# Two-stage attention and FP4 feed-forward kernel: grid passes interleaved with the next job's small operations, turns later in the slot, products two tasks ahead, attention division on ScalarE

### Which function is being tuned?

```python
def fp4_quant_dequant(x):                      # blocks of 16 along the last dim
    xb = x.reshape(shape[:-1] + (shape[-1] // 16, 16))
    scale = jnp.maximum(jnp.max(jnp.abs(xb), axis=-1, keepdims=True) / 6.0, 1e-12)
    xn = xb / scale
    idx = jnp.searchsorted(_MID, jnp.abs(xn))  # grid 0 .5 1 1.5 2 3 4 6
    return (_GRID[idx] * jnp.sign(xn) * scale).reshape(shape)

xn = _layernorm(x)                             # x: (16, 2048, 1024) f32
# attention (linear, 16 heads of 64)
q, k, v = elu(xn @ Wq.T) + 1, elu(xn @ Wk.T) + 1, xn @ Wv.T
attn = (q @ (k.T v)) / maximum(q @ k.sum, 1e-6)
local = width-3 convolution of xn along the sequence
s = (attn + local) @ Wp.T + bp
# feed-forward, every operand through fp4_quant_dequant
h = silu(xq @ wgate.T) * (xq @ wup.T)          # 1024 -> 2816
g = silu(hq @ wdown.T)                         # 2816 -> 1024
out = x + s * g
```

### What does the change do?

In stage 2, VectorE's front and back become one `step`: the first grid pass of the job before runs between the block maximum and the scale of this job, the second between the scale and the reciprocal. Of the attention only the maximum and the reciprocal of the sums stay on VectorE, as part of a step; the multiplication moves to ScalarE (`divide`), as one activation for each head (16 of 128x64 a tile, where VectorE had three operations). ScalarE takes the absolute values of x after the next gate, and divides after the absolute value of h. TensorE does both halves of `project` before it turns the next x. In stage 1, VectorE's moments and front are interleaved in the same way, the grid passes stand on either side of `leave`, fronts run three tasks ahead, GpSimd's products two tasks ahead and behind the output, ScalarE normalises before it copies turned tiles out, and TensorE turns x after the first unit of a slot (before: ahead of it) and weights after the second (before: after the first).

```diff
 # gpsimd1
+                product(LEAD + 1)
                 for s in range(NSLOT):
...
-                        e.wait_ge(wback, w + 1)
-                        if w + 1 < NW:
-                            product(w + 1)
                         output(w)
+                        if w + 2 < NW:
+                            product(w + 2)
 # vector1, the loop over slots
                 for s in range(NSLOT):
-                    g, sp = divmod(s, 12)
-                    w = task_of(s)
+                    w, i = task_of(s), tile_of(s)
                     if w is not None:
-                        back(w)
+                        grid_up(w)
                     if tile_of(s - 1) is not None:
                         shift(tile_of(s - 1))
                     if s:
-                        leave(s - 1)
-                    if w is not None and w + 2 < NW:
-                        front(w + 2)
-                    if tile_of(s) is not None:
-                        moments(tile_of(s))
-                leave(NSLOT - 1)
+                        leave(s - 1, 0)
+                    if w is not None:
+                        grid_down(w)
+                    if s:
+                        leave(s - 1, 1)
+                    front(w + 3 if w is not None and w + 3 < NW else None, i)
+                leave(NSLOT - 1, 0)
+                leave(NSLOT - 1, 1)
 # scalar1, the loop over slots
-                    if tile_of(s - 2) is not None:
-                        evac_x(tile_of(s - 2))
-                    if task_of(s - 1) is not None:
-                        evac_w(task_of(s - 1))
                     w = task_of(s)
                     if tile_of(s - 1) is not None:
                         norm(tile_of(s - 1))
+                    if tile_of(s - 2) is not None:
+                        evac_x(tile_of(s - 2))
                     if w is not None and w + 1 < NW:
                         absolute(w + 1)
+                    if task_of(s - 1) is not None:
+                        evac_w(task_of(s - 1))
 # tensor1
-                    if tile_of(s - 2) is not None:
-                        turn(("x", tile_of(s - 2)))
                     for u, kind, a, b in units_of(s):
...
-                        if u % 2 == 0 and task_of(s - 1) is not None:
+                        if u % 2 == 0 and tile_of(s - 2) is not None:
+                            turn(("x", tile_of(s - 2)))
+                        if u % 2 and task_of(s - 1) is not None:
                             turn(("w", task_of(s - 1)))
 # vector2
+            def attend_max(j, r):
+                p0, m = AR[r]
+                e.wait_ge(at_mm, 3 * j + r + 1)
+                e.tensor_scalar(rden[:, p0:p0 + m, :], pair(0, m)[:, :, 128:130], 1e-6, None,
+                                ALU.max).then_inc(rmax, 1)
+
+            def attend_divide(j, r):
+                p0, m = AR[r]
+                e.wait_ge(rmax, 3 * j + r + 1)
+                e.reciprocal(rden[:, p0:p0 + m, :], rden[:, p0:p0 + m, :]).then_inc(rden_up, 1)
...
+            def step(n, b=None, rest=None):
...
+                e.tensor_reduce(bsc2[:, n % 4, 0:nb], blk3, AX.X, ALU.max,
+                                apply_absolute_value=True).then_inc(most, 1)
+                if b is not None:
+                    grid_up(b)
+                e.wait_ge(most, n + 1)
+                e.tensor_scalar(bsc2[:, n % 4, 0:nb], bsc2[:, n % 4, 0:nb], 1.0 / 6.0, 1e-12,
+                                ALU.mult, ALU.max).then_inc(scaled, 1)
+                if b is not None:
+                    grid_down(b)
+                e.wait_ge(scaled, n + 1)
+                e.reciprocal(brs2[:, n % 2, 0:nb], bsc2[:, n % 4, 0:nb]).then_inc(recip, 1)
+                if rest is not None:
+                    attend_max(*rest)
+                e.wait_ge(recip, n + 1)
                 e.tensor_tensor(blk3, blk3, brs2[:, n % 2, 0:nb].unsqueeze(2).broadcast_to([P, nb, 16]),
                                 ALU.mult).then_inc(prod, 1)
+                if rest is not None:
+                    attend_divide(*rest)
...
                 for k in range(NSEG):
                     n = job["h", j, k]
-                    front(n)
-                    if k == 1 and j:
-                        attend(j - 1, 2)
-                    if k or j:
-                        back(n - 1)
+                    rest = {5: (j, 0), 0: (j - 1, 1), 1: (j - 1, 2)}.get(k)
+                    step(n, n - 1 if j or k else None, rest if j or k == 5 else None)
                     if k in (1, 2) and j + 1 < NT:
-                        front(n + 1)
-                        back(n)
-                    if k == 0 and j:
-                        attend(j - 1, 1)
+                        step(n + 1, n)
...
-                    if k == 5:
-                        attend(j, 0)
 # scalar2
+            def divide(j, r):
...
+                e.wait_ge(rden_up, 3 * j + r + 1)
...
+                for p in range(m):
+                    for h in range(2):
+                        c = (p0 + p) * P + HD * h
+                        act = e.activation(att[:, c:c + HD], pair(0, m)[:, p, HD * h:HD * h + HD], AF.Copy,
+                                           scale=rden[:, p0 + p, h:h + 1])
+                act.then_inc(at_up, 1)
...
                     gate(j, k)
+                    if k in (2, 3) and j + 1 < NT:
+                        absolute(job["x", j + 1, k - 2])
...
+                    absolute(job["h", j, k])
+                    if k < 2 and j:
+                        divide(j - 1, k + 1)
+                    if k == 5:
+                        divide(j, 0)
                     if k == 4 and j + 1 < NT:
                         evac_x(j + 1)
-                    absolute(job["h", j, k])
...
-                    if k in (1, 2) and j + 1 < NT:
-                        absolute(job["x", j + 1, k - 1])
 # tensor2
                 if j:
                     project(j - 1, 0)
+                    project(j - 1, 1)
                 if j + 1 < NT:
                     turn_x(j + 1)
-                if j:
-                    project(j - 1, 1)
```

More of the change, by code:

```diff
@@ L181, in build_program @@
             kvacc = sm1("kvacc")
+            parts = sm1("parts")
+            aggr = sm1("aggr")
+            wmost = sm1("wmost")
+            wscaled = sm1("wscaled")
+            wraised = sm1("wraised")
             wfront = sm1("wfront")
@@ L193, in build_program @@
             kvz = sm1("kvz")
-            v_seq = sm1("v_seq1")
             ev_of = {"x": x_ev, "w": w_ev}
@@ L364, in vector1, with part @@
             def vector1(e):
-                s_ = Signal(v_seq)
-                def moments(i):
+                def part(i):
                     e.wait_ge(x_in[i % 2], 16 * (i // 2 + 1))
@@ L371, in moments, with gather, variance @@
                     for h in range(2):
[L372 to L375, removed]
+                        e.bn_stats(bn[:, i % 2, h, :], x_sb[:, i % 2, 512 * h:512 * h + 512]
+                                   ).then_inc(parts, 1)
+                def gather(i):
+                    e.wait_ge(parts, 2 * i + 2)
+                    e.bn_aggr(mv[:, i % 2, :], bn[:, i % 2].rearrange("p a b -> p (a b)")
+                              ).then_inc(aggr, 1)
+                def variance(i):
+                    e.wait_ge(aggr, i + 1)
                     e.tensor_scalar(mv[:, i % 2, 1:2], mv[:, i % 2, 1:2], EPS, None,
@@ L382, in shift, with front, grid_up @@
                                            ALU.mult, ALU.mult).then_inc(xst, 1)
[L384 to L397, removed]
+                def front(w, i=None):
+                    if i is not None:
+                        part(i)
+                    if w is not None:
+                        sw = tasks[w][3]
+                        nb = sw // 16
+                        e.wait_ge(w_in[w % 4], 16 * (w // 4 + 1))
+                        e.tensor_reduce(bsc[:, w % 4, 0:nb],
+                                        ws[:, w % 4, 0:sw].rearrange("p (b k) -> p b k", k=16),
+                                        AX.X, ALU.max, apply_absolute_value=True).then_inc(wmost, 1)
+                    if i is not None:
+                        gather(i)
+                    if w is not None:
+                        e.wait_ge(wmost, w + 1)
+                        e.tensor_scalar(bsc[:, w % 4, 0:nb], bsc[:, w % 4, 0:nb], 1.0 / 6.0, 1e-12,
+                                        ALU.mult, ALU.max).then_inc(wscaled, 1)
+                    if i is not None:
+                        variance(i)
+                    if w is not None:
+                        e.wait_ge(wscaled, w + 1)
+                        if w >= 2:
+                            e.wait_ge(wy, w - 1)
+                        e.reciprocal(brs[:, w % 2, 0:nb], bsc[:, w % 4, 0:nb]).then_inc(wfront, 1)
+                def grid_up(w):
                     sw = tasks[w][3]
@@ L400, in back, with grid_down, leave @@
                     e.wait_ge(wabs, w + 1)
```

(83 more changed lines are left out.)

### What does the profiler show before the change?

How to read it: one execution, slowest core, us unless ns; L and a number is a source line. 1 busy time by engine, 2 the same in 40 slices (tenths; PEclk the granted TensorE clock), 3 DMA queues, 4 the chain that set the end, 5 groups by cost and what they waited for, 6 DMA issues and landing times.

```text
span 1970.8 us, 33673 instructions; the slowest of 8 cores (1960.8 to 1970.8 us)
## 1 busy us (share of the span) xinstructions
PE 1692.0 (86%) x9837; PEld 852.2 (43%) x10016; DVE 1532.3 (78%) x2712; ACT 791.3 (40%) x1202; POOL 643.5 (33%) x522
## 2 busy tenths in 40 slices
PE   1688888888893699899998999889999899998998
PEld 1333343433441344444444444444444444444444
DVE  7588898888972788787887778887787877887874
ACT  3355555555551233333333333333333333333332
POOL 6345455555542122232222222223222232222322
PEclk9899899999997799999999999999999999999999
DMA  9644444344327011121111211111111112111211
GB/s 206 154 117 144 135 140 133 122 150 149 101 80 199 28 47 49 44 71 53 44 49 44 68 56 44 49 44 60 60 49 48 45 59 64 45 49 44 69 45 38
DMA packets 147764, 157.51 MB, mean 80 GB/s; under 512 B 95617, under 2 KB 116097, under 8 KB 147330
## 3 DMA queue, kind: packets, MB, share of 16 engines
q1 hardware_dynamic: 140162, 146.95, 24.6%
q0 software_dynamic: 7424, 8.40, 2.9%
HBM read 124.40 MB, written 39.32 MB: 83 GB/s over the span
## 4 chain that ended last, share of the span: by engine, by line
DVE 27%; PE 24%; issue 11%; POOL 2%; SPq 2%; DMA 2%; ACT 1%; DVEq 1%; ACTq 0%; POOLq 0%
PE psG L1029 6%; PE psH L1035 6%; DVE bsc L858 6%; PE psD L1074 5%; PE psD L1119 4%; DVE hs L873 4%; DVE hs L852 3%; DVE bsc L861 3%; DVE brs L864 3%; DVE xf L873 2%; DVE hs L875 2%; SPq L769 2%; POOL xq L804 2%; DVE hs L866 1%; DVE xf L875 1%
## 5 line engine op out<-in xcount | busy, mean ns | idle before, releaser
L804 POOL TENSOR_TENSOR hq<-hs,bsc 128x512 bf16<-128x512 f32 x192 | 189.1, 985 | 782.0 <-DVE hs L875 767.1
L1029 PE MATMUL psG<-wgT,xqT 128*128 128x512 bf16 (+1 forms) x1472 | 333.3, 365 | 7.0 <-ACT hs L962 2.2
L1035 PE MATMUL psH<-wuT,xqT 128*128 128x512 bf16 (+1 forms) x1505 | 335.6, 362 | 1.6
L1074 PE MATMUL psD<-wdT,hqT 128*128 128x512 bf16 x1375 | 324.0, 380 | 1.8
L954 ACT ACTIVATE zz<-hs 128x512 bf16<-128x512 f32 x192 | 114.0, 594 | 386.8 <-DVE hs L866 386.7
L1035 PEld LDWEIGHTS psH<-wuT,xqT 128*128 128x128 bf16 x1536 | 151.0, 98 | 155.4 <-issue 1.9
L1029 PEld LDWEIGHTS psG<-wgT,xqT 128*128 128x128 bf16 x1536 | 150.2, 100 | 156.4 <-issue 14.2
L852 DVE TENSOR_TENSOR hs<-hs,psH 128x512 f32<-128x512 f32 x192 | 123.2, 642 | 109.5 <-PE psH L1035 78.8
L309 POOL TENSOR_TENSOR ws<-ws,brs 128x1024 f32<-128x1024 f32 (+1 forms) x68 | 131.2, 1930 | 180.4 <-DVE ws L403 173.0
L1074 PEld LDWEIGHTS psD<-wdT,hqT 128*128 128x128 bf16 x1408 | 131.4, 98 | 129.5 <-issue 1.3
L1119 PE MATMUL psD<-wP,xam 128*128 128x512 bf16 x512 | 154.6, 457 | 25.8 <-ACT xam L982 25.8
(11 more groups left out here) (92 smaller groups left out, 2569.3 us busy)
## 6 DMA issues: line engine op xcount, KB each, us to landing
x_sb<-x SPq DMA_DIRECT2D x32, 512.0 KB, 4.0
xf<-x SPq DMA_DIRECT2D x32, 512.0 KB, 4.4
xres<-x SPq DMA_DIRECT2D x32, 512.0 KB, 3.5
out<-xres SPq DMA_DIRECT2D x64, 256.0 KB, 2.0
ws<-wg SPq DMA_DIRECT2D x22, 512.0 KB, 3.7
ws<-wu SPq DMA_DIRECT2D x22, 512.0 KB, 3.8
ws<-wd SPq DMA_DIRECT2D x16, 512.0 KB, 4.5
xnT_d<-xnT SPq DMA_DIRECT2D x8, 1024.0 KB, 6.7
```

Of the source, the lines that this page charges most:

```text
L804: e.tensor_tensor(dst.rearrange("p (b k) -> p b k", k=16), source(n).rearrange("p (b k) -> p b k", k=16), bsc2[:, n % 4, 0:nb].unsqueeze(2 ...
L1029: mm = e.matmul(psG[m % 2][:, 0:w], xqT[:, j % 2, kc, :], wgT[:, kc, s0:s0 + w], start=(kc == 0), stop=(kc == KC - 1))
L1035: mm = e.matmul(psH[m % 2][:, 0:w], xqT[:, j % 2, kc, :], wuT[:, kc, s0:s0 + w], start=(kc == 0), stop=(kc == KC - 1))
L1074: mm = e.matmul(psD[:, 512 * h:512 * h + 512], hqT[:, m % 4, c, :], wdT[:, gk, 512 * h:512 * h + 512], start=(gk == 0), stop=(gk == DC - 1))
```

### How fast was the old version?

| | before |
|---|---|
| time, median of 3 runs | 1973.92 us (lowest 1970.63, highest 2070.95) |
| profiled execution, its own time | 1972.53 us |
| profiled execution, span of its slowest core | 1970.8 us |
| TensorE (PE) busy | 1692.0 us, 86% of the span |
| VectorE (DVE) busy | 1532.3 us, 78% |
| ScalarE (ACT) busy | 791.3 us, 40% |
| GpSimd (POOL) busy | 643.5 us, 33% |
| PE busy from 100 to 500 us (stage 1) | 339.2 of 400 us |
| PE busy from 800 to 1800 us (stage 2) | 922.5 of 1000 us |
| granted TensorE clock, mean, slowest core | 0.953 of full speed |

### What was expected?

Stage 2 was taken as paced alternately by TensorE and VectorE. From 1974 us, minus 74 for stage 2, plus 15 for ScalarE's division, minus 35 for stage 1, gave 1880 us, range 1840 to 1940 us.

### Faster or slower?

The kernel now needs 5.6% more time.

The changed kernel takes 2082.61 us (median of 4 runs, 2079.79 to 2084.63), the kernel before 1972.56 us in the same comparison. The ratio is 1.056, 95% interval 1.054 to 1.058: 5.6% slower, where 4.8% faster was forecast. Single disturbed executions are left out of the ratios, such as the highest of the kernel before, 2070.95 us, and one of 2075.87 us with the gate moved, which is left out of that time too.

What follows compares the result with a forecast made beforehand.

Steps and rivals of the forecast that it cites:

- The step that failed: Stage 2: gaps filled and attention multiplication moved take 109 us off VectorE, 3.7 us a tile; 74 us of time counted on.
- The forecast that the wait before the turn of x is hidden: Stage 2, TensorE: projecting whole before turning x hides the 58.4 us wait, a half projection being about 1.9 us of work.
- The rival named in the prediction: Stage 2: first grid pass waits for the absolute value, 3.2 us a tile, leaving 1950 to 1980 us; within 2%: 0.17.
- The cost of the division on ScalarE: Stage 2: 16 small activations a tile, an estimated 4 us, can hold up gates and absolute values; 15 us given back.
- Stage 1: Turning weights and x one unit later halves TensorE's waits of 26.7 and 32.6 us: 30 us, scaled to 35 us.

### Why was the prediction wrong?

**The main cause of the measured outcome.** The interleaved step, in which the grid passes of one job run between the small operations of the next, puts VectorE's product with the reciprocal of the scale right behind the second grid pass and the reciprocal, and so at the moment at which GpSimd begins the output that the second grid pass released. Each of the two reads two operands from SBUF, and the product is held up: 1336 ns in the mean instead of 653 ns for h, 1443 instead of 693 ns for x, 179 us of VectorE over the kernel. With nothing changed but a wait that starts GpSimd's output after the product, the product took 649 ns and the kernel 1932.9 us instead of 2082.6 us. With the step alone put into the kernel before, the product took 1341 ns and the kernel 2032.7 us instead of 1971.0 us. With the step alone undone in the changed kernel, the product took 743 ns and the kernel 1984.8 us. The step alone thus costs about 60 of the 110 us; the other 50 us came only with the other parts of the change beside it, and what brings them was not fully separated.

**The step that failed** is the one that said the change takes far more off VectorE than TensorE waits, 109 us in 1220, and that the scale "ran next to GpSimd's output and now stands clear of it". The parts of it came: the gaps before scale and reciprocal went from 51.1 us to none, the attention multiplication left VectorE, the scale fell from 305 to 172 ns. The total did not: VectorE's busy time in stage 2 rose from 1044.0 to 1082.3 us, since the sum put the new neighbour of GpSimd's output at nothing. The 305 ns were themselves the sign that an operation of VectorE stands still while GpSimd works. In the kernel before, the output that ran beside a job of x began under the block maximum, which it doesn't lengthen, and only its tail met a short operation, the scale:

```profile
1027.92 0.68 DVE L858 TENSOR_REDUCE bsc<-xf 128x32 f32<-128x512 f32 x1
1028.71 0.60 DVE L861 TENSOR_SCALAR bsc<-bsc 128x32 f32<-128x32 f32 x1
...
1028.21 1.06 POOL L804 TENSOR_TENSOR xq<-xf,bsc 128x512 bf16<-128x512 f32 x1 [3.46 <-DVE xf L875]
```

The scale ends at 1029.31 us, 0.04 us after the output, and takes 0.60 us where it takes 0.18 us alone. The prediction asked whether the scale leaves that place, and not which operation comes into it. It was the product, which met the whole output. With the collision taken away, the kernel took 1932.9 us, inside the forecast range of 1840 to 1940 us: of the forecast gain of 94 us, 40 us came then. It was 52 us faster than with the step undone, so the step itself gains once its product runs alone.

**The forecast that the wait before the turn of x is hidden** held, and brought nothing: 58.4 us became 0.1 us, but TensorE then stood 82.8 us before the next turn of h, for ScalarE's copy of the turned x. A wait on the chain is only removed if what it waited for comes earlier. Here a part of it is that x came later, as each of VectorE's steps was longer. But with the collision taken away, by a wait that itself starts each output later, it was still 60.1 us in 1180 us (before the projection it was 3.4 us): projecting first moved this wait more than it hid it.

**The rival named in the prediction** was that the first grid pass would wait for the absolute value, some 0.4 us in each job, and that the time would be 1950 to 1980 us. The mechanism was nearly absent: 13.6 us in 1220 us. VectorE waited instead for the gate, 224.1 us. But that wait is not the main cause: with ScalarE's gate moved ahead of the absolute value it was gone, and the kernel still took 2038.0 us.

**The cost of the division on ScalarE** was given as 4 us a tile of its time and 15 us in all. Sixteen activations of 0.22 us are 3.5 us a tile, as estimated. But with the multiplication put back on VectorE the changed kernel took 2049.0 us, 34 us less, although VectorE then had more to do: in this kernel, beside the collision, what the division costs on ScalarE's side is at least 34 us, over twice the 15 us of the prediction. What it costs without the collision was not measured.

**Stage 1** was to give 35 us and gave 11 us (620.3 to 609.3 us up to the first matmul of stage 2's gate). TensorE's waits before turns fell from 59.3 us to 17.9 us in the stretch from 100 to 560 us, as the later turns were meant to do. In their place came waits before the units themselves, nearly all for VectorE to empty a PSUM bank: 23.0 instead of 5.1 us before key units and 13.0 instead of 0.7 us before query units. VectorE's first grid pass there takes 1471 ns in the mean instead of 1234 ns. That GpSimd's product beside it is the reason is argued from the traces alone; no run took it away.

### What carries over to other kernels?

When operations are reordered to fill small gaps, draw for each operation that another engine can hold up which instruction of that engine will run beside it in the new order; the release that starts it is part of the order. A small operation whose mean time is well above its shortest one is a warning that a long one in its place will lose more. And a long wait on an engine is not a loss by itself: VectorE's wait for the gate was 224 us in the slow kernel and 244 us in the one that was 150 us faster, and moving the gate so that it went gained 45 us. The collision, which no wait showed and only a mean duration did, was worth 150 us.

### What did the runs show of the hardware?

VectorE's product, with two SBUF inputs, when it started 0.16 us behind GpSimd's output, ended 0.54 or 0.55 us after it: 1.44 us beside an output of 1.06 us, 1.01 us beside one of 0.62 us, 0.69 us alone. GpSimd's operation was not longer for it (985 and 984 ns). An operation with one SBUF input can be held as well: in the kernel before, the scale took 0.60 us beside the last part of an output, and 1.22 us once beside GpSimd's addition of the update to the residual, against 0.18 us alone; the block maximum, with one SBUF input too, stayed at 0.69 us.

TensorE's waits can cost more than their own length. Windows of the changed kernel, with the granted clock as the third last number (core 4; a wait of 2.3 us lies in the first one, full work in the other two):

```profile
core 4: us, PE busy (x) PEld busy (x) DVE busy (x) ACT busy (x) POOL busy (x), PEclk, DMA share, GB/s
1200.40:1203.00 2.60, 0.31 (x7) 0.33 (x7) 1.67 (x3) 1.82 (x3) 1.33 (x2) 1.00 0.00 0
1203.10:1206.30 3.20, 3.20 (x11) 1.19 (x9) 2.92 (x8) 0.60 (x1) 1.65 (x2) 0.54 0.43 164
1208.50:1216.00 7.50, 7.50 (x46) 3.73 (x44) 3.61 (x9) 3.89 (x12) 0.62 (x1) 1.00 0.40 140
```

After the wait the clock was granted at 0.54, close to the lower of its two levels (1.2 of 2.4 GHz), and eight matmuls took 3.43 us instead of 1.89 us. In the kernel before the same happened after a wait of 2.04 us. In the kernel with the output moved away, one wait of 1.78 us in the same place was followed by matmuls at full speed, 1.89 us for eight. And with stage 2's step undone, where the waits before turn, attention and projection were at most 1.4 us, the granted clock was 1.00 from 720 to 1900 us, against 0.98 with the output moved away. The kernel with the step undone was nevertheless the slower of the two; TensorE's waits in it add up to 122.6 us (47.4 + 31.5 + 28.4 + 13.7 + 1.6) in this stretch, against 74.9 us (60.1 + 6.1 + 5.3 + 3.4).
